# Score stacks filled by SBUF to SBUF transfers, norms folded into weights, the root on Pool, and new orders

## Chip, cores and metric

The kernel runs on all eight cores of one Trainium2 chip, each core with 4 of the 32 batch items and no traffic between cores. The time is the device time of the slowest core in microseconds (us), the median of several runs. Each core has five engines that run in order and wait for each other by semaphores: TensorE (PE, matmuls), VectorE (DVE), ScalarE (ACT), GpSimd (Pool) and SyncE (SP, which here only issues transfers), and 16 DMA engines.

## What is computed

Eight layers in a row on x (32 x 112 x 256, float32), with a context of 375 tokens. Attention has 16 heads of 16:

```
L0   xn = layer_norm(x);   q = xn@Wq+bq; k = context@Wk+bk; v = context@Wv+bv
     out = softmax(q k^T * 16**-0.5) v;  x = x + out@Wo + bo      # weights rounded to three values
L1S  xn = rmsnorm(x, w1);  self attention with an input mask;   x = x + ...
L1C  cross attention to the context with an input mask;         x = x + ...
MOE  shared FFN + top 2 of 8 expert FFNs (all 9 computed)
L2   cross attention, context normalised too;  then F2: x + gelu(y@w1+b1)@w2+b2
L3S  causal self attention;  L3C  cross attention;  F3: FFN
```

## The kernel before

A core handles its layers in two groups, L0 L1S L1C and L2 F2 L3S L3C F3, with the nine expert passes between them. Work is cut into units, one batch item in one layer: group 0 has units 0 to 11 (L0.0 is unit 0, L1S starts at 4, L1C at 8), group 1 units 0 to 19. A cross attention unit has 375 keys (376 columns with padding), a self attention unit 112.

Each engine's program is a list of steps written out in `ORDERS`; `S7.2` is piece 7 of step S of unit 2. An engine runs its list in order and waits at each step for its inputs, so a step that waits holds up all that stands behind it. The steps that matter here: `STAT` normalises x (DVE) and adds the output bias (Pool); `XT` transposes it and splits it into a high and a low part (every product is computed as three products of such parts, `split_product`); `K`, `V`, `Q` are the projections (PE), `KL`, `QS`, `QH`, `QL` the DVE steps that make the parts of k and q (`kHL`, `qHL`); `S` the scores, whose row maxima DVE takes piece by piece; `NM` and `NMS` transpose the negated maxima and put them into `qS`; `T` the transposed scores with the maxima in them, `exp` by ACT into `P`; `AV`, `BT`, `BR`, `BN`, `OT`, `OL`, `O` the output; `OX` adds it to x, and `RS` is the next norm's factor: two moments and then a root by bit guess and three Newton rounds, nine or ten tiny DVE instructions a unit.

The score matmuls read two stacks, `kS` and `qS` (line L1305). A stack holds, for a pair of heads, 64 rows per head: the 16 rows of the maxima or ones, and k high, k high, k low against q high, q low, q high (16 rows each; zeros in `qS` where the maxima come later). So one matmul gives the split product. Both exist twice, for even and odd units. They are filled through DRAM: `KD` and `QD` (L859) write the parts to `k_scratch` and `q_scratch` with four transfers each, and when these have landed `KR` (L869, L871) and `QR` (L879, L881) read them into 32, 16 or 48 rows of the stack, four transfers each. The reads also wait until the `T` steps of the unit two before (`t_psum`) have read the stack. All are issued by SP, in the order of its list.

`root_step` and `rstd_steps` (L242 to L268) are the root; `READ_BY` says which signal frees a PSUM bank.

## Time and profile before

| | us |
|---|---|
| median of 3 runs (lowest, highest) | 871.35 (867.67, 898.58) |
| the profiled execution, its own time | 867.95 |
| its span on the slowest core, from the first instruction to the last | 866.2 |
| spans of the eight cores | 849.9 to 866.2 |
| mean granted TensorE clock of the cores | 0.883 to 0.899 |

The profile is that of core 3, the slowest. The span is 1.75 us shorter than the execution, and the execution 3.4 us shorter than the median. The granted clock is a share of 2.4 GHz; its two levels are 1.0 and 0.5 (1.2 GHz).

### The profile page before, as it was taken

How to read it: one execution, taken by the hardware profiler on the slowest of the kernel's cores; microseconds unless marked ns; L12 is line 12 of the kernel's file. 1: busy time of each engine (PE TensorE's matmuls, PEld its weight loads, DVE VectorE, ACT ScalarE, POOL GpSimd, SP SyncE). 2: the span in 40 equal slices, each digit the busy share in tenths (PEclk: the TensorE clock that was granted, in tenths of full speed). 3: DMA queues.
4: the chain of work that ended last, by engine and by line, in shares of the span. 5: the costliest groups of instructions: out<-in, count | busy, mean ns of one | idle time of the engine just before them, and what ended most of it. 6: DMA issues, size and time to landing. Idle time of an engine off the chain costs nothing. (4 is left out here: it accounts for less than half of the span.)

```text
span 866.2 us, 15895 instructions; the slowest of 8 cores (849.9 to 866.2 us)
## 1 busy us (share of the span) xinstructions
PE 712.8 (82%) x5746; PEld 622.2 (72%) x5746; DVE 541.9 (63%) x1571; ACT 433.8 (50%) x935; POOL 83.7 (10%) x82
## 2 busy tenths in 40 slices
PE   0549889887889849999999995787889898698786
PEld 0547678776777639998999994666668877576575
DVE  5636667565778576655557436566758547586673
ACT  3324547342455446555554444564675356365673
POOL 4420100012120000000000002200001002110010
PEclk9967979666999869999999998799989769897899
DMA  5686643348765023333442103987201536866300
GB/s 162 209 159 151 141 76 82 99 88 175 167 156 128 14 65 118 115 99 116 115 115 98 50 1 93 214 177 171 49 2 58 120 84 133 162 122 155 74 2 22
DMA packets 87149, 93.89 MB, mean 108 GB/s; under 512 B 56488, under 2 KB 81440, under 8 KB 83616
## 3 DMA queue, kind: packets, MB, share of 16 engines
q1 hardware_dynamic: 86096, 91.87, 44.8%
q8 instruction: 47, 0.77, 0.4%
q10 hardware_dynamic: 976, 1.00, 0.4%
q14 instruction: 30, 0.25, 0.1%
HBM read 72.50 MB, written 20.35 MB: 107 GB/s over the span
## 5 line engine op out<-in xcount | busy, mean ns | idle before, releaser
L1305 PE MATMUL psum<-kS,qS 128*112 128x376 f32 (+1 forms) x384 | 125.7, 400 | 54.7 <-DMA qS<-q_scratch 32.4
L1305 PEld LDWEIGHTS psum<-kS,qS 128*112 128x112 f32 x384 | 68.7, 211 | 80.3 <-DMA qS<-q_scratch 34.5
L1331 PE MATMUL psum<-qS,kS 128*125 128x224 f32 (+1 forms) x448 | 96.1, 317 | 9.5 <-DVE qS L1120 3.8
L1331 PEld LDWEIGHTS psum<-qS,kS 128*125 128x125 f32 (+1 forms) x448 | 76.2, 203 | 26.2 <-DVE qS L1120 8.5
L1104 DVE TENSOR_REDUCE L2mx<-psum 112x1 f32<-112x375 f32 x128 | 66.2, 542 | 39.9 <-PE psum L1305 38.4
L181 PE MATMUL psum<-MOEw2H,MOEhH 128*112 128x256 f32 x288 | 81.2, 282 | 3.8 <-DVE x_all L1567 3.8
L181 PE MATMUL psum<-MOEw2L,MOEhH 128*112 128x256 f32 x288 | 80.9, 281 | 0.0
L181 PE MATMUL psum<-MOEw2H,MOEhL 128*112 128x256 f32 x288 | 80.8, 281 | 0.0
L1000 ACT ACTIVATE L2P<-psum 125x448 f32<-125x448 f32 (+1 forms) x112 | 57.0, 544 | 35.5 <-PE psum L1331 23.4
L1471 ACT ACTIVATE MOEhf<-psum 128x448 f32<-128x448 f32 x72 | 39.9, 554 | 68.9 <-PE psum L181 65.0
L1000 ACT ACTIVATE L0P<-psum 125x448 f32<-125x448 f32 (+1 forms) x112 | 57.0, 545 | 28.1 <-PE psum L1337 20.2
L1100 DVE CUSTOM_DVE_ANT_0 L0junk<-psum,L0mb 112x112 f32<-112x112 f32 (+1 forms) x128 | 47.2, 404 | 21.2 <-PE psum L1305 20.9
L1579 DVE TENSOR_TENSOR MOEhL<-MOEhf,MOEhH 128x448 fp32r<-128x448 f32 x72 | 44.2, 622 | 25.8 <-ACT MOEhH L1471 25.8
L181 PE MATMUL psum<-MOEhnH,MOEw1H 128*128 128x448 f32 x144 | 54.1, 375 | 4.6 <-DVE MOEhnL L1511 4.6
L181 PEld LDWEIGHTS psum<-MOEw2H,MOEhH 128*112 128x112 f32 x288 | 50.5, 175 | 4.8 <-DVE x_all L1567 4.7
L181 PE MATMUL psum<-MOEhnL,MOEw1H 128*128 128x448 f32 x144 | 53.7, 373 | 0.0
L181 PE MATMUL psum<-MOEhnH,MOEw1L 128*128 128x448 f32 x144 | 53.5, 372 | 0.0
L181 PEld LDWEIGHTS psum<-MOEw2L,MOEhH 128*112 128x112 f32 x288 | 50.5, 175 | 0.2
L181 PEld LDWEIGHTS psum<-MOEw2H,MOEhL 128*112 128x112 f32 x288 | 50.4, 175 | 0.0
L1104 DVE TENSOR_REDUCE L0mx<-psum 112x1 f32<-112x375 f32 x64 | 33.4, 542 | 26.4 <-PE psum L1305 25.6
L906 POOL TENSOR_TENSOR x_all<-x_all,row 112x256 f32<-112x256 f32 x24 | 25.4, 1057 | 178.9 <-DVE L2xn L1057 174.5
L1471 ACT ACTIVATE MOEhH<-psum 128x448 fp32r<-128x448 f32 x72 | 39.7, 551 | 0.0
(266 smaller groups left out, 1857.1 us busy)
## 6 DMA issues: line engine op xcount, KB each, us to landing
kS<-k_scratch SPq DMA_DIRECT2D x32, 376.0 KB, 7.3
w1f<-ffn_w_dram SPq DMA_DIRECT2D x9, 1024.0 KB, 8.4
w2f<-ffn_w_dram SPq DMA_DIRECT2D x9, 1024.0 KB, 5.4
qS<-q_scratch SPq DMA_DIRECT2D x48, 168.0 KB, 3.5
k_scratch<-L0kHL SPq DMA_DIRECT2D x32, 188.0 KB
kS<-k_scratch SPq DMA_DIRECT2D x32, 188.0 KB, 8.2
k_scratch<-L2kHL SPq DMA_DIRECT2D x32, 188.0 KB
attn_w<-attn_w_dram SPq DMA_DIRECT2D x5, 1024.0 KB, 5.2
```

The lines of the kernel that those rows point to most:

```text
L181: ins = pe.matmul(out, lhsT[a], rhs[b], start=first and n == 0, stop=last and n == 2)
L906: pool.tensor_tensor(x[:, un.n, :], x[:, un.n, :], y.row(m, "b2" if y.ffn else "bo", S), ALU.add)\
L1000: act.activation(P[0:y.KS, i, kt, 4 * quad:4 * quad + 4, :], PS[0:y.KS, k % 2, 0:4 * S].rearrange("p (j s) -> p j s", j=4), ACT.Exp)\
L1100: ins = dve.tensor_tensor_reduce(out=junk[:, k % 2, j * y.KEYS:(j + 1) * y.KEYS], in0=sc, in1=mb[:, un.par, 0:y.KEYS], scale=1.0, scalar=- ...
L1104: ins = dve.reduce_max(mx[:, h:h + 1], sc, AX.X)
L1305: ins = pe.matmul(PS[0:S, 2 + k % 2, n * y.KP:(n + 1) * y.KP], qS[:, un.par, h // 2, h % 2, :], kS[:, un.par, h // 2, 0:y.KP], start=n == ...
L1331: ins = pe.matmul(PS[0:y.KS, k % 2, 2 * S * n:2 * S * (n + 1)], kS[:, un.par, j, kt * y.KS:(kt + 1) * y.KS], qS[:, un.par, j, :, :], start ...
L1471: ins = act.activation(dst, PS[:, k % 4, 0:TOK], ACT.Silu)
L1579: dve.tensor_tensor(hT[1][:, k, :], hf[:, k % 2, :], hT[0][:, k, :].bitcast(F32), ALU.subtract)\
```

## The change

- The DRAM scratch goes. `KA`, `KB`, `QA`, `QB` copy each part of `kHL` and `qHL` (both now double) from its 128 partitions into 16 rows of the stack, one transfer per half of the heads and slot: six for k and six for q, and `QZ` writes zeros from SBUF into two places. The high parts (`KA`, `QA`) wait for `k_sb` and `q_hi` alone. All of them wait for `t_psum` of the unit two before. The heads are reordered in the weights (`by_half`) so that 16 consecutive rows match.
- The norm's gain and the scale 1/4 are multiplied into the weights' parts, and the norm's bias becomes a bias of q, k, v and of the output row: new steps `BQ`, `BO` (PE) and `BC`, `BW` (DVE), once a layer. With that `XT`, `OT` and `C` are one ACT instruction each rather than four, four and two; q is split straight from PSUM (`QH` goes to ACT where there is no mask).
- `RT`: the root is two Pool instructions (`pow`). `NMS`, one copy by DVE and one by ACT before, is two copies by ACT.
- All ten lists of `ORDERS` are new.

```diff
@@ layers, sync
-                elif st in ("KD", "QD"):
...
-                    what, scratch, kept, width = (("k", t["k_scratch"][un.par], kHL, y.KP) if st == "KD" else
-                                                  ("q", t["q_scratch"][un.par, :, 1:], qHL, S))
-                    sp.wait_ge(*sg.after(what + "_lo", un))
-                    if before:
-                        sp.wait_ge(*sg.after(f"{what}_stacked{un.par}", before))
-                    for part in range(2):
-                        for c in range(C):
-                            sp.dma_start(scratch[8 * c:8 * c + 8, part, :, 0:width],
-                                         kept[:, part, c, 0:width].bitcast(F32))\
-                              .then_inc(sg[f"{what}_kept{un.par}"], 16)
...
+                elif st == "QZ":
...
+                        sp.dma_start(qS[64 * b:64 * b + 16, un.par, :, b, :].bitcast(F32),
+                                     m["zeros"][:, :].unsqueeze(1).broadcast_to([16, H // 2, S]))                          .then_inc(sg[f"q_stacked{un.par}"], 16)
+                elif st in ("KA", "KB", "QA", "QB"):
...
+                    what, high = st[0].lower(), st[1] == "A"
+                    kept, stack, width = (kHL, kS, y.KP) if what == "k" else (qHL, qS, S)
+                    halves = (k,) if what == "k" and y.cross else range(2)
+                    sp.wait_ge(*sg.after({"KA": "k_sb", "KB": "k_lo", "QA": "q_hi", "QB": "q_lo"}[st], un, k + 1))
+                    if before:
+                        sp.wait_ge(*sg.after("t_psum", before))
+                    for b in halves:
+                        source = kept[:, un.par, 0 if high else 1, b, 0:width].bitcast(F32)
+                        for slot in ((1, 2) if what == "k" else (1, 3)) if high else ((3,) if what == "k" else (2,)):
+                            rows = stack[64 * b + 16 * slot:64 * b + 16 * slot + 16, un.par]
+                            place = rows[:, :, 0:width] if what == "k" else rows[:, :, b, :]
+                            sp.dma_start(place.bitcast(F32), source).then_inc(sg[f"{what}_stacked{un.par}"], 16)
@@ layers, gpsimd
+                if st == "RT":
...
+                    pool.tensor_scalar(m["root"][:, 1, cols], var, EPS, 1.0, ALU.add, ALU.mult).then_inc(sg["var_eps"], 1)
+                    pool.wait_ge(*sg.after("var_eps", un))
+                    pool.tensor_tensor(m["rs"][:, cols], m["root"][:, 1, cols], m["power"][:, :], ALU.pow)\
+                        .then_inc(sg["rstd"], 1)
@@ layers, scalar
-                    for dst in (xT, xH):
-                        for c in range(C):
-                            ins = act.activation(dst[:, c, :], PS[:, BANK[st, k, un.g], c * S:(c + 1) * S],
-                                                 ACT.Identity, bias=0.0 if y.rms else y.col(m, "b", c),
-                                                 scale=y.col(m, "g", c))
-                    ins.then_inc(sg["xt_sb"], 1)
+                    act.activation(xH[:, :, :], PS[:, BANK[st, k, un.g], 0:C * S].rearrange("p (c s) -> p c s", c=C),
+                                   ACT.Identity).then_inc(sg["xt_sb"], 1)
+                elif st == "QH":
...
+                    act.wait_ge(*sg.after("b_col", Unit(group, un.g - un.n)))
...
+                    for c in range(C):
+                        ins = act.activation(qHL[:, un.par, 0, c, :], PS[:, BANK["Q", 0, un.g], c * S:(c + 1) * S],
+                                             ACT.Identity, bias=y.bias_col(m, "bq", c))
+                    ins.then_inc(sg["q_hi"], 1)
@@ layers, tensor
+                elif st == "BO":
...
+                    for c in range(C):
+                        ins = pe.matmul(PS[0:S, b, 0:D], bvB[:, c, :], m["w"][:, O_, c, :], start=c == 0,
+                                        stop=c == C - 1)
@@ ORDERS, group 0
-        "pool": """VC0.0 STAT0.0 STAT0.1 CS0.1 STAT0.2 STAT0.3 STAT0.4 STAT0.5 CS0.2 CS0.3 STAT0.6 STAT0.7 CS0.8 STAT0.8
+        "pool": """VC0.0 CS0.1 STAT0.0 STAT0.1 STAT0.2 STAT0.3 STAT0.4 STAT0.5 CS0.2 CS0.3 RT0.0 RT0.1 STAT0.6 RT0.2 STAT0.7
```

Where instructions stand, in the order of each engine's program. First SP at unit 2 of group 0 (the third of L0; `q_lo` and `k_lo` tell that a part is made, `t_psum` that the unit two before is through with the stack). Before:

```order
L859 DMA k_scratch<-L0kHL 8x16x376 [waits k_stacked0,k_lo]
L859 DMA k_scratch<-L0kHL 8x16x376 x3
L879 DMA qS<-q_scratch 48x8x112 [waits t_psum,q_kept0]
L881 DMA qS<-q_scratch 16x8x112
L879 DMA qS<-q_scratch 48x8x112
L881 DMA qS<-q_scratch 16x8x112
L869 DMA kS<-k_scratch 32x8x376 [waits t_psum,k_kept0]
L871 DMA kS<-k_scratch 16x8x376
L869 DMA kS<-k_scratch 32x8x376
```

and now:

```order
L873 DMA qS<-L0qHL 16x8x112 [waits t_psum,q_lo]
L873 DMA qS<-L0qHL 16x8x112
L873 DMA kS<-L0kHL 16x8x376 [waits t_psum,k_lo] x2
L873 DMA kS<-L0kHL 16x8x376 [waits t_psum,k_sb]
L873 DMA kS<-L0kHL 16x8x376
L873 DMA kS<-L0kHL 16x8x376 [waits t_psum,k_sb]
L873 DMA kS<-L0kHL 16x8x376
L873 DMA qS<-L0qHL 16x8x112 [waits t_psum,q_hi]
L873 DMA qS<-L0qHL 16x8x112 x3
L856 DMA qS<-zeros 16x8x112 [waits t_psum]
L856 DMA qS<-zeros 16x8x112
```

Eight transfers stood behind `t_psum`, four ahead of it; now all fourteen stand behind it.

Second PE, where the scores of unit 2 begin among the transposed scores of unit 1 (L1305 and L1386 are `S`, L1331 and L1412 are `T`). Before:

```order
L1331 MATMUL psum<-qS,kS 125x224 [waits p_exp]
L1331 MATMUL psum<-qS,kS 125x224
L1331 MATMUL psum<-qS,kS 125x224 [waits p_exp]
L1331 MATMUL psum<-qS,kS 125x224
L1305 MATMUL psum<-kS,qS 112x376 [waits s_max,k_stacked0,q_stacked0]
L1305 MATMUL psum<-kS,qS 112x376 [waits s_max]
```

and now:

```order
L1412 MATMUL psum<-qS,kS 125x224 [waits p_exp]
L1412 MATMUL psum<-qS,kS 125x224
L1386 MATMUL psum<-kS,qS 112x376 [waits s_max]
L1386 MATMUL psum<-kS,qS 112x376 [waits s_max,k_stacked0,q_stacked0]
L1412 MATMUL psum<-qS,kS 125x224 [waits p_exp]
L1412 MATMUL psum<-qS,kS 125x224
```

Six of unit 1's twelve `T` pieces stood ahead of unit 2's first score piece and the last behind its sixth; now five stand ahead, and the last stands behind the tenth of sixteen.

Third DVE and Pool at the root after unit 0 (L1104 and L1162 are score maxima of unit 2). DVE before:

```order
L247 TENSOR_SCALAR root<-mv 112x1
L1104 TENSOR_REDUCE L0mx<-psum 112x1
L1195 SCALAR_TENSOR_TENSOR root<-mv,root 112x1
L1104 TENSOR_REDUCE L0mx<-psum 112x1
L249 TENSOR_SCALAR root<-root 112x1
L1104 TENSOR_REDUCE L0mx<-psum 112x1
L251 TENSOR_SCALAR root<-root 112x1
L1104 TENSOR_REDUCE L0mx<-psum 112x1
L255 SCALAR_TENSOR_TENSOR root<-root 112x1
L1104 TENSOR_REDUCE L0mx<-psum 112x1
L258 SCALAR_TENSOR_TENSOR root<-root 112x1
```

DVE now, and Pool now:

```order
L304 BN_STATS xst<-x_all 112x6
L1162 TENSOR_REDUCE L0mx<-psum 112x1 x2
L1173 TENSOR_SCALAR nmx<-L0mx,L0amb 112x2x8
L1162 TENSOR_REDUCE L0mx<-psum 112x1 x2
L305 BN_AGGR mv<-xst 112x2
L1162 TENSOR_REDUCE L0mx<-psum 112x1
L1251 SCALAR_TENSOR_TENSOR root<-mv 112x1
```

```order
L898 CAST cH<-ctx 128x2x375 [waits v_psum,k_psum,ctx_in1]
L900 TENSOR_TENSOR cL<-ctx,cH 128x2x375 [waits c_hi]
L884 TENSOR_SCALAR root<-root 112x1 [waits rstd_step]
L886 TENSOR_TENSOR rs<-root,power 112x1 [waits var_eps]
L884 TENSOR_SCALAR root<-root 112x1 [waits rstd_step]
L886 TENSOR_TENSOR rs<-root,power 112x1 [waits var_eps]
```

The nine root instructions between the maxima are gone from DVE; Pool takes them up as two, behind the context split of unit 3.

## Rows read from the trace of the kernel before

**Rows 1.** The page: the span, and PE's busy time, share and instructions.
```profile
span 866.2 us, 15895 instructions; the slowest of 8 cores (849.9 to 866.2 us)
...
PE 712.8 (82%) x5746; PEld 622.2 (72%) x5746; DVE 541.9 (63%) x1571; ACT 433.8 (50%) x935; POOL 83.7 (10%) x82
```

**Rows 2.** Busy time by stretch: both layer groups, experts, L1S, L3S; header names the columns.
```profile
core 3: us, PE busy (x) PEld busy (x) DVE busy (x) ACT busy (x) POOL busy (x), PEclk, DMA share, GB/s
28.00:308.00 280.00, 232.77 (x2032) 196.33 (x2032) 180.46 (x685) 126.29 (x314) 31.87 (x28) 0.83 0.56 127
318.00:527.00 209.00, 196.04 (x1318) 187.45 (x1318) 117.83 (x229) 106.44 (x178) 0.39 (x1) 0.97 0.29 92
527.00:866.20 339.20, 279.84 (x2378) 235.24 (x2378) 219.33 (x597) 188.88 (x430) 38.90 (x36) 0.87 0.48 104
140.00:223.00 83.00, 71.28 (x584) 61.67 (x584) 52.31 (x269) 35.85 (x97) 9.75 (x8) 0.73 0.52 119
680.00:743.00 63.00, 51.72 (x419) 45.17 (x417) 37.22 (x110) 30.32 (x73) 8.12 (x7) 0.82 0.56 114
```

**Rows 3.** Waits, total us, times, longest; PE's and VectorE's.
```profile
DVE L2mx L1104 <- PE psum L1305: 38.4, 37, 5.6
PE psum L1305 <- DMA qS<-q_scratch: 32.4, 9, 10.7
```

**Rows 4.** Waits of the queue SyncE issues from.
```profile
SPq L876 <- PE psum L1331: 17.0, 4, 9.1
```

**Rows 5.** SyncE's queue in order of time, first unit of L0.
```profile
34.20 3.72 SPq L859 DMA_DIRECT2D k_scratch<-L0kHL  x4
38.16 3.31 SPq L859 DMA_DIRECT2D q_scratch<-L0qHL  x4
...
51.04 0.43 SPq L879 DMA_DIRECT2D qS<-q_scratch  x1
```

**Rows 6.** PE in order of time, the first score matmul of L0's first unit.
```profile
61.64 0.66 PE L1305 MATMUL psum<-kS,qS 128*112 128x376 f32 x1 [10.70 <-DMA qS<-q_scratch]
```

**Rows 7.** SyncE's queue, the first stack transfer of L0's third unit.
```profile
84.03 0.32 SPq L879 DMA_DIRECT2D qS<-q_scratch  x1
```

**Rows 8.** PE: first unit's last transposed score matmuls; third unit's first score matmul.
```profile
83.14 0.43 PE L1331 MATMUL psum<-qS,kS 128*125 128x224 f32 x2
...
97.42 0.57 PE L1305 MATMUL psum<-kS,qS 128*112 128x376 f32 x2 [2.80 <-issue]
```

**Rows 9.** k's four stack transfers of a unit of L1C: 32 rows, then 16 rows.
```profile
L869 SPq DMA_DIRECT2D kS<-k_scratch x2: 308/368/429, 268.4 to 269.3; - x2
...
DMA to landing us min/median/max: 4.7/6.0/7.2
L871 SPq DMA_DIRECT2D kS<-k_scratch x2: 448/448/449, 268.8 to 269.8; - x2
...
DMA to landing us min/median/max: 5.7/7.0/8.3
```

**Rows 10.** L1S's first unit: first stack transfer, and the first score matmul.
```profile
132.12 0.31 SPq L879 DMA_DIRECT2D qS<-q_scratch  x1
...
138.68 0.87 PE L1305 MATMUL psum<-kS,qS 128*112 128x112 f32 x7 [0.66 <-DMA kS<-k_scratch]
```

**Rows 11.** Groups of instructions: busy us, mean ns of one, idle before.
```profile
L1013 ACT ACTIVATE qS<-psum 16x448 fp32r<-16x448 f32 x48 | 25.7, 536 | 18.6 <-PE psum L1315 17.6
...
L957 ACT ACTIVATE L2xT<-psum,col 128x112 f32<-128x112 f32 x40 | 15.6, 441 | 10.2 <-PE psum L1219 10.2
...
L1120 DVE CAST qS<-psum 16x448 fp32r<-16x448 f32 x48 | 29.1, 607 | 13.1 <-PE psum L1315 12.6
...
L255 DVE SCALAR_TENSOR_TENSOR root<-root 112x1 f32<-112x1 f32 x84 | 19.0, 226 | 1.6
...
L906 POOL TENSOR_TENSOR x_all<-x_all,row 112x256 f32<-112x256 f32 x24 | 25.4, 1057 | 178.9 <-DVE L2xn L1057 174.5 <-DVE L0xn L1057 4.4
...
L411 POOL MEMSET cL<- 128x2 f32 x1 | 0.1, 101 | 0.0
```

More of the change, by code:

```diff
@@ L87, in col, with by_norm, gain, bias_col @@
         return m["col"][:, at:at + 1]
+    def by_norm(self, i):
+        return i == 0 or (i in (1, 2) and (self.ctx_ln or not self.cross))
+    def gain(self, m, i, c):
+        at = COLS[self.name + "g"] + c
+        return (m["col"] if i else m["quart"])[:, at:at + 1]
+    def bias_col(self, m, p, c):
+        if p == "bq" or (p == "bk" and self.bias and self.by_norm(1)):
+            return m["bias"][:, self.index, ("bq", "bk").index(p), c:c + 1]
+        return self.col(m, p, c)
     def row(self, m, p, n):
@@ L837, in _ @@
                         sp.wait_ge(*sg.after("w_lo", un.before(B)))
+                        if un.before(B).layer.bias:
+                            sp.wait_ge(*sg.after("r_psum", Unit(group, un.g - un.n - B)))
                     if y.ffn:
@@ L905, in _ @@
                         pool.wait_ge(*sg.after("xn", un))
+                        if not y.ffn:
+                            pool.wait_ge(*sg.after("r_set", Unit(group, un.g - un.n)))
                         pool.tensor_tensor(x[:, un.n, :], x[:, un.n, :], y.row(m, "b2" if y.ffn else "bo", S), ALU.add)\
@@ L925, in _ @@
                     staged, hi, _ = wide_weight(which, half)
-                    act.activation(hi, staged, ACT.Identity).then_inc(sg["fw_hi"], 1)
+                    act.activation(hi, staged, ACT.Identity, bias=0.0,
+                                   scale=y.col(m, "g", half) if which == "w1" else 1.0).then_inc(sg["fw_hi"], 1)
                 elif st == "HS":
@@ L1026, in _ @@
                 elif st == "HB":
                     dve.wait_ge(*sg.after("ht_psum", un, k + 1))
+                    dve.wait_ge(*sg.after("b_col", Unit(group, un.g - un.n)))
                     if prev:
@@ L1128, in _ @@
+                    if un.back(1, lambda z: z.in_mask):
                         dve.wait_ge(*sg.after("q_lo", prev))
[L1129 to L1137 removed]
@@ L1229, in _ @@
                                   c == 0, c == C - 1).then_inc(sg["h_psum"], 1)
+                elif st == "BQ":
+                    if y.ffn:
+                        pe.wait_ge(*sg.after("w_in", un, 16))
+                    elif y.index:
+                        pe.wait_ge(*sg.after("w_in", un))
+                    b = take(st, k, un)
+                    if y.ffn:
+                        flat = m["w"][:, :, :, :].rearrange("p i c d -> p (i c d)").rearrange("p (a b) -> p a b", a=C)
+                        parts = [flat[:, :, n * 128:(n + 1) * 128] for n in range(HC)]
+                    else:
+                        parts = [m["w"][:, i, :, n * 128:(n + 1) * 128] for i in (Q_, K_, V_) if y.by_norm(i)
+                                 for n in range(C)]
+                    for n, part in enumerate(parts):
+                        for c in range(C):
+                            ins = pe.matmul(PS[:, b, n:n + 1], part[:, c, :], y.col(m, "b", c), start=c == 0,
+                                            stop=c == C - 1)
+                    ins.then_inc(sg["b_psum"], 1)
+                elif st == "BO":
+                    pe.wait_ge(*sg.after("b_col", un))
+                    b = take(st, k, un)
+                    for c in range(C):
+                        ins = pe.matmul(PS[0:S, b, 0:D], bvB[:, c, :], m["w"][:, O_, c, :], start=c == 0,
+                                        stop=c == C - 1)
+                    ins.then_inc(sg["r_psum"], 1)
                 elif st == "HT":
```

560 lines of the change are left out of this document (288 added, 272 removed).

## The prediction

> **What bounds the kernel now.** I read the page first: PE is busy 712.8 of 866.2 us [rows 1], so 153 us are idle, and no other engine is near its limit. The windows then say where: the experts' stretch runs at 94% PE and clock 0.97, while the two layer groups have 47 idle us of 280 and 59 of 339, at clocks of 0.83 and 0.87 [rows 2]. The change touches only the groups. Next the waits: PE's longest with one cause is for the stack transfers, 32.4 us in 9 places, one of 10.7; DVE waits 38.4 us on PE's scores in L2 alone; SP's queue stands 17.0 us in 4 places for `T` [rows 3, 4]. Last, in order of time, what a unit waits for. In L0's unit 2 the last `T` of unit 0 ends at 83.57; its first read of scratch is issued at 84.03; its first score matmul starts at 97.42 [rows 7, 8], although PE had `T` and `S` of unit 1 to do meanwhile. So a cross unit's scores start some 13.8 us after the `T` of the unit two before, and those 13.8 are transfers. In L1S the like takes 6.6 us from first issue to first score [rows 10]. PE fills nearly all of it with another unit's work, so this loop, two stacks deep, sets the pace in about 12 of the 24 attention units, and the arithmetic chain from x to `QL` sets it in the others.
>
> **The change part by part**, against the profiled execution of 867.95 us (span 866.2 and 1.75 around it). It was 3.4 us faster than the median of the runs; I take the same difference off both.
>
> *The first units of the groups.* DRAM staging goes. In unit 0 of L0 eight writes are issued from 34.20 to 41.5, the first `qS` read goes out at 51.04, and the first score comes at 61.64 after 10.70 us of waiting for it [rows 5, 6]. Now high parts may go at once, and nothing goes twice. New in the way: `FL` moved behind, so its cover is gone only if it is late itself, which is far off (priced 0). **−9** (0 to −10.7).
>
> *Other waits of PE ended by a transfer:* 32.4 − 10.7 = 21.7 us in 8 places [rows 3]. These are cross units whose own low parts came last, plus the start of L2; the hop through DRAM was last there, and the `T` bound or `QL` is late next. **−12** (0 to −21.7).
>
> *Cross units bound by `T`.* Eight transfers stood behind `t_psum`; now 14 do, each into 16 rows: six of k and eight for q. For the price of one: in L1C k's four transfers, issued at 268.4, 268.8, 269.3 and 269.8, land 4.7, 5.7, 7.2 and 8.3 us later, so at 273.1, 274.5, 276.5 and 278.1, the 16-row ones (188 KB) adding 1.4 and 1.6 us, the 32-row one (376 KB) 2.0 [rows 9]. So a transfer of half the bytes into half the rows costs 0.75 of the large one. The first took 4.7, so 2.7 of it is start. A load is now 2.7 + 6 x 1.6 + 8 x 0.49 (57 KB at that rate) = 16.2 us against 13.8, +2.4 each. Twelve cross units have a unit two before; I take 8 as bound so: **+19**. Both ends: if only the issue interval counts (448 ns in the same rows, say 0.5; 2.7 + 14 x 0.5 = 9.7) it is −4.1 each; if each k transfer cost the 32-row one's 2.0 and q's in proportion, +6 each: −33 to +48 for 8.
>
> The landings show 16 rows drawing 118 to 134 GB/s against 188 for 32 rows [rows 9]. The Trainium skill speaks against this change in the same direction: the page "SBUF — State Buffer", section "Door 1: The DMA port swizzle (why `[64,N]` ≈ `[32,N]`)", has 16 partitions reach four ports of sixteen, 104 GB/s at 1 MiB. By it (an estimate) one k transfer is 1.8 us, and the load 17.5 rather than 16.2; the row is a little faster.
>
> *Self units.* All transfers are small now: 2.7 + 14 x 0.49 = 9.6 us if bound by `T`, against 6.6 [rows 10]. Units bound by their low parts lose the write to scratch and its landing: eight writes took 7 us to issue for a cross unit [rows 5], and 8 or more of the reads now go ahead of `QL`. +3 for about four units, −5 for about four of the rest (a part of it hidden): **−5** (+16 to −24).
>
> *DVE's relief.* `NMS` by DVE is 29.1 us, the root steps 252 x 0.226 = 57 for all 28 units (some 50 of them in the groups), q's splits some 13 [rows 11]: 90 us of the 400 DVE is busy in the groups [rows 2]. DVE is busy 65% of them and often waits for PE itself [rows 3], so most is off the path; what counts is a score maximum that no longer queues behind nine root steps, and `T` with it. I take a sixth: **−15** (0 to −60).
>
> *The chain of a unit.* `XT` and `OT` become one ACT instruction for four: −3 x 0.44 each [rows 11]. `NMS` on ACT alone: a second copy behind the first, +0.54 twice. The root: nine steps, 2.0 us, against two on Pool. A `pow` stands nowhere in the trace; bounds are a Pool memset of 2 columns, 0.10, and `STAT`'s add over 256 columns, 1.06; it has one column, so I take 0.4 each, −1.2. Net −2.7 a unit, worth anything only where x's chain is last, at some 3 or 4 layer borders: **−9** (0 to −18). Pool runs in order: `RT0.0` and `RT0.1` stand behind the split of unit 3's context, and `STAT` behind them; `STAT` waits for DVE 178.9 us in all [rows 11], so Pool is early, and I price that at 0 (+4 if the split of 375 columns is late at one border).
>
> *Order.* Unit 1's last `T` stands behind unit 2's tenth score piece instead of the sixth. SP has all 14 transfers of unit 3 queued behind that `T`. A pair of such matmuls is 0.43 to 0.57 us [rows 8]: four pieces **+2** (0 to +8). *Layer set-up* (`BQ`, `BO` on PE, `BC`, `BW` on DVE, gains in the weights) lies beside other work but in L0, where nothing hides it: **+3** (0 to +8). *Clock.* PE's half clock in L1S (0.73) and L3S (0.82) goes with gaps: 71.28 of 83 and 51.72 of 63 us busy [rows 2]. Shorter gaps give back part of it: **−5** (0 to −20).
>
> Sum: −9 −12 +19 −5 −15 −9 +2 +3 −5 = −31. The execution would be 837, the median **840**; 820 to 857 with the terms half off.
>
> **The rivals.**
>
> *A, the loads are cheap.* Transfers into different groups of 16 rows run beside each other, and only their issue counts: 9.7 us instead of 16.2. For it: 14 targets in eight row groups, all within one queue; in rows 9 the landings overlap the issues [rows 9]. Against: there each small transfer added 1.4 to 1.6 us though its neighbours had other rows. Twelve units by −4.1 are −49, but the groups have 106 idle PE us in all [rows 2], of which the other terms take half, so I take −20 in place of +19: the sum is −70, and execution 798, median **801**. A rule that says otherwise stands in the Trainium skill, "SBUF — State Buffer", "Can I just issue two DMAs to hit both halves?": two at once to partitions 0 and 64 gain 6%, as they serialise. By that rule A falls and the load stays near the forecast's.
>
> *B, slower: fourteen 16-row transfers as the new pace.* Price: the load takes 19.8 us in all 12 cross units, 6 more than now, as when each 16-row k transfer costs the 32-row one's 2.0 and each q one 0.63. For it: all six k transfers now wait for the `T` of the unit two before, four DRAM writes no longer run ahead of it, and eight cores load at once. Then PE idles ahead of S(n), the next `T` ends later by the same, and nothing catches up: +6 x 12 = +72 in place of +19, so +22 in all, and a median of **893**. It decides from the load that uses up the other terms' 50 us in 12 units, 4.2 more than now, so 18.0 us; slower by 2% it is from 19.4.
>
> *C, the relief is off the path.* DVE, the chain and the clock give nothing (+29), for PE's row of waits names transfers first and DVE's own are waits for PE [rows 3]. Then median **869**: no difference.
>
> **How the numbers follow.** Forecast 0.50; A 0.20; B 0.10; C 0.20. What a measurement here can tell from no change is about 2%: 17.4 us, so faster means under 853.9 and slower above 888.8. The forecast's own range is 820 to 857, nine tenths of it faster; A is all faster; C is all within, with an edge to either side; B is two thirds slower, and C's and the forecast's tails add some. So faster 0.67, same 0.21, slower 0.12. The range takes in A's centre and C and leaves out B and the far half of A: 800 to 882.
>
> **What the profile after would show.** Right: the first score of L0 at about 52; no `DMA` wait of PE over 5 us there; from the last `T` of unit n − 2 to the first score of unit n 15 to 17 us in L1C and L3C, and 9 to 10 in L1S; DVE's busy time down by some 90; PE's by under 10; `RT` at 0.3 to 0.5 us an instruction. Forecast wrong for A: loads of 10 us and PE idle with no transfer named. Wrong for B: SP's waits on `t_psum` small and PE's on transfers over 80 us. Wrong for C: DVE's busy time down and PE's idle time in the groups unchanged at about 100. What would break all of it: a `pow` of several us, with x's chain late at every unit, or a clock that falls where PE now has gaps it had not.

## The result and the profile after

The changed kernel takes 875.33 us (median of ten runs, 871.85 to 878.81) where the kernel before takes 869.27: a ratio of 1.0063, interval 1.0035 to 1.0090. So it is slower by 0.6%, within the 2% that count as no difference. Forecast were 840, a gain of 31 us, and a range of 800 to 882. Some executions of every kernel run in a slower state, at a lower clock on half of the cores; times are medians of all runs, ratios are of the others alone.

The page of the profile after, its slowest core (it answers to [rows 1]):

```profile
span 871.4 us, 15888 instructions; the slowest of 8 cores (859.7 to 871.4 us)
...
PE 705.4 (81%) x5890; PEld 640.0 (73%) x5890; DVE 476.2 (55%) x1259; ACT 417.5 (48%) x848; POOL 101.0 (12%) x139
...
L1386 PE MATMUL psum<-kS,qS 128*112 128x376 f32 (+1 forms) x384 | 127.2, 405 | 93.3 <-DMA qS<-L0qHL 33.8
```

VectorE lost 66 us and PE 7, yet the span grew by 5. PE now sits idle 93.3 us ahead of the score matmuls, where the same group (L1305) showed 54.7 before.

The windows, to be held against [rows 2] (both groups; the experts):

```profile
28.00:308.00 280.00, 220.76 (x2046) 193.78 (x2045) 154.69 (x560) 125.99 (x282) 37.85 (x50) 0.84 0.57 92
318.00:527.00 209.00, 198.15 (x1331) 190.11 (x1330) 115.25 (x225) 103.47 (x174) 1.78 (x2) 0.97 0.28 88
527.00:870.00 343.00, 280.19 (x2493) 250.40 (x2493) 179.32 (x418) 171.91 (x373) 48.41 (x66) 0.85 0.47 74
```

In the groups the transfer engines are as busy as before (0.57 and 0.47 against 0.56 and 0.48) for 28% to 29% fewer bytes a second (92 and 74 against 127 and 104 GB/s).

PE's waits for the stacks (to [rows 3], where nine took 32.4; a tenth, for `kS`, took 0.7):

```profile
PE psum L1386 <- DMA qS<-L0qHL: 33.8, 8, 8.0
PE psum L1386 <- DMA qS<-zeros: 24.1, 6, 6.7
PE psum L1386 <- DMA kS<-L2kHL: 19.4, 2, 13.7
PE psum L1386 <- DMA qS<-L2qHL: 11.0, 3, 5.3
```

That is 88.3 us in 19 places: 19 of 24 attention units start with PE waiting for their own load. VectorE, which was to be relieved, waits in turn for PE's scores, in group 1 for 75.5 us where [rows 3] had 38.4:

```profile
DVE L2mx L1162 <- PE psum L1386: 75.5, 51, 14.4
```

One such loop in order of time, unit 10 of group 0 (the third of L1C). The last `T` matmul of unit 8, all of SyncE's issues for unit 10, and the first score matmul:

```profile
238.53 0.46 PE L1412 MATMUL psum<-qS,kS 128*125 128x224 f32 x2
```

```profile
239.25 3.76 SPq L873 DMA_DIRECT2D kS<-L0kHL  x6
243.07 1.28 SPq L856 DMA_DIRECT2D qS<-zeros  x2
244.45 3.73 SPq L873 DMA_DIRECT2D qS<-L0qHL  x6
```

```profile
254.81 0.97 PE L1386 MATMUL psum<-kS,qS 128*112 128x376 f32 x2 [5.43 <-DMA qS<-L0qHL]
```

`T` ends at 239.0, the score comes 15.8 us later, and PE idles for the last 5.4 of them. For L1S's first unit the time of [rows 10], from the first transfer's issue to the first score, reads 10.6 instead of 6.6.

**Where the time went**, stage by stage. Each stage runs from its first score matmul to the next stage's (L1C and L2 to their last `T`, L3C too), in the profiled execution of each kernel; the later columns belong to experiments below.

| us | before | after | b_direct | a_third | a_short | a_qfirst |
|---|---|---|---|---|---|---|
| start | 61.6 | 46.2 | 65.5 | 48.2 | 47.2 | 47.2 |
| L0 | 77.1 | 83.7 | 91.3 | 70.0 | 76.3 | 68.8 |
| L1S | 84.5 | 72.4 | 94.9 | 69.0 | 64.2 | 72.4 |
| L1C | 81.2 | 96.9 | 74.0 | 86.8 | 86.4 | 86.3 |
| experts, to L2's first score | 253.1 | 258.0 | 256.3 | 258.2 | 259.4 | 252.9 |
| L2 | 78.7 | 91.9 | 81.8 | 95.2 | 83.4 | 84.4 |
| F2, L3S | 107.0 | 96.1 | 101.0 | 99.0 | 93.5 | 93.8 |
| L3C | 84.3 | 89.2 | 85.8 | 88.5 | 78.0 | 84.3 |
| end | 38.7 | 37.0 | 38.9 | 38.0 | 38.7 | 38.0 |
| span | 866.2 | 871.4 | 889.5 | 852.9 | 827.1 | 828.1 |

Neighbouring stages have to be added up before they are read, as the new orders also move work across their borders. L1S and L1C before, then after:

```profile
138.70:223.20 84.50, 72.78 (x598) 63.17 (x598) 53.44 (x278) 37.15 (x100) 9.75 (x8) 0.74 0.51 118
223.20:304.40 81.20, 71.36 (x704) 58.59 (x702) 58.74 (x227) 41.06 (x99) 7.97 (x6) 0.94 0.50 108
```

```profile
129.90:202.30 72.40, 57.60 (x506) 52.26 (x506) 39.30 (x211) 30.55 (x71) 13.08 (x16) 0.76 0.48 95
202.30:299.20 96.90, 77.89 (x761) 68.76 (x761) 55.11 (x197) 45.74 (x98) 10.93 (x14) 0.85 0.50 66
```

L1S holds 92 matmuls fewer than before and L1C 57 more, so L1S's 12.1 us less and L1C's 15.7 more are in part the same work in another row; together the two took 165.7 us and take 169.3. By such sums the start and L0 gained 8.8 us and the end 1.7, while L1S with L1C lost 3.6, the stretch up to L2's first score 4.9, and L2 to L3C 7.2. Ahead of L2's first score PE waits 13.7 us for k's last transfer of unit 0, which comes amid weights and contexts.

The scores of unit n begin one **load** after the last `T` of unit n − 2, and that `T` ends an **offset** after the scores of unit n − 1 began; load plus offset is the pace. For unit 10 after: 15.8 + 9.3 = 25.2 us; before: 15.6 + 4.2 = 19.8. Over the twelve cross units that have a unit two before, the loads add up to 214 us before and 206 after, the offsets to 27 and 56: the pace grew by 22 us in sum, though the loads did not. Just ahead of these twelve first scores PE idled 29 us before and 59 after. Load and offset are a way to add the time up; whether either can be shortened by itself is what the experiments ask.

### The profile page after: what moved, and what is told of

Same layout as the page of the kernel before. It is cut to its first block and busy times, and to the rows that moved or that the text cites. A ratio compares the mean times of both kernels' runs of the same rounds, so it can differ in the third digit from the quotient of the medians.

```text
span 871.4 us, 15888 instructions; the slowest of 8 cores (859.7 to 871.4 us)
## 1 busy us (share of the span) xinstructions
PE 705.4 (81%) x5890; PEld 640.0 (73%) x5890; DVE 476.2 (55%) x1259; ACT 417.5 (48%) x848; POOL 101.0 (12%) x139
## 5 line engine op out<-in xcount | busy, mean ns | idle before, releaser
L1386 PE MATMUL psum<-kS,qS 128*112 128x376 f32 (+1 forms) x384 | 127.2, 405 | 93.3 <-DMA qS<-L0qHL 33.8
L1386 PEld LDWEIGHTS psum<-kS,qS 128*112 128x112 f32 x384 | 72.7, 222 | 109.5 <-DMA qS<-L0qHL 36.1
L1162 DVE TENSOR_REDUCE L2mx<-psum 112x1 f32<-112x375 f32 x128 | 66.0, 544 | 76.1 <-PE psum L1386 75.5
L1412 PE MATMUL psum<-qS,kS 128*125 128x224 f32 (+1 forms) x448 | 96.3, 319 | 4.6 <-ACT qS L1025 2.0
L1412 PEld LDWEIGHTS psum<-qS,kS 128*125 128x125 f32 (+1 forms) x448 | 81.0, 211 | 13.1 <-ACT L2P L1012 3.3
L1657 DVE TENSOR_TENSOR MOEhL<-MOEhf,MOEhH 128x448 fp32r<-128x448 f32 x72 | 44.2, 623 | 24.8 <-ACT MOEhH L1551 24.8
L1162 DVE TENSOR_REDUCE L0mx<-psum 112x1 f32<-112x375 f32 x64 | 32.7, 542 | 34.6 <-PE psum L1386 34.3
L1025 ACT ACTIVATE qS<-psum 16x448 fp32r<-16x448 f32 x48 | 25.3, 527 | 42.7 <-PE psum L1396 42.4
```

The costliest lines, as they stand in the source:

```text
L1025: act.activation(qS[0:16, un.par, 4 * k:4 * k + 4, 0, :], PS[0:16, BANK["NM", k, un.g], 0:S].unsqueeze(1).broadcast_to([16, 4, S]), ACT.Id ...
L1162: ins = dve.reduce_max(mx[:, h:h + 1], sc, AX.X)
L1386: ins = pe.matmul(PS[0:S, 2 + k % 2, n * y.KP:(n + 1) * y.KP], qS[:, un.par, h // 2, h % 2, :], kS[:, un.par, h // 2, 0:y.KP], start=n == ...
L1412: ins = pe.matmul(PS[0:y.KS, k % 2, 2 * S * n:2 * S * (n + 1)], kS[:, un.par, j, kt * y.KS:(kt + 1) * y.KS], qS[:, un.par, j, :, :], start ...
L1657: dve.tensor_tensor(hT[1][:, k, :], hf[:, k % 2, :], hT[0][:, k, :].bitcast(F32), ALU.subtract)\
```

## The experiments

Kernels whose name begins with a_ start from the changed kernel, those with b_ from the kernel before. Ratios are to the kernel before on the same chip, with the 95% interval; the changed kernel has 1.0063.

### Is it TensorE's order? a_tfirst, b_tfirst

```diff
@@ ORDERS, L0, pe (of many such)
-            T5.9 S0.10 S1.10 BT0.8 S2.10 T6.9 T7.9 S3.10 S4.10 K0.11 T8.9 T9.9 S5.10 XT0.11 S6.10 T10.9 K1.11 T11.9 S7.10
+            T5.9 S0.10 T6.9 T7.9 T8.9 T9.9 T10.9 T11.9 S1.10 BT0.8 S2.10 S3.10 S4.10 K0.11 S5.10 XT0.11 S6.10 K1.11 S7.10
```

> The changed kernel with one edit: on TensorE the transposed score pieces of a unit are moved ahead of the next unit's score pieces as far as their inputs allow (and on ScalarE the exponentials with them). Theory 'load plus offset': a cross unit's scores start one load (about 16 us, 14 transfers) after the last T of the unit two before, and that T ends an offset after the previous unit's scores began, so the pace per unit is load plus offset. The edit takes the offset from some 8 us to 3 in the nine places, so the time falls by 20 to 40 us, to 835 to 855. Theory 'load only': what stands in TensorE's order does not matter as it is busy in between, the load is what became longer; time within 5 us of the changed kernel's 875. Theory 'PE bound': T bunched together waits for ScalarE's exponentials; slower by 5 to 15.

> The kernel before with the same edit of TensorE's and ScalarE's order (all cross units but the second of L3C). Its offsets are smaller, 6 us in the mean, and its loads 14 us. 'Load plus offset': offset down to about 2, so 10 to 20 us faster than before, 850 to 860. 'Load only' or 'PE bound': no change or a few us slower.

Measured: 878.86 us, 1.013 (1.0065 to 1.019), and 884.99, 1.021 (1.016 to 1.026). Nothing is gained and the second is clearly slower: the first theory's price for this edit was wrong in both. In a_tfirst the offsets of the twelve units fell from 56 to 18 us in sum and their loads grew from 206 to 245, so the pace is the same to 0.1 us. In b_tfirst the offsets fell from 27 to 9 and the loads grew from 214 to 247. For unit 11 of a_tfirst the `T` of unit 9 now ended 10.8 us ahead of q's low part (251.2 and 262.0), and the load became 19.3: there the projections, which stand late too, were the last to come. In L0 of b_tfirst the offsets fell to 2.8 and 0.2, and the loads went from 13.8 and 13.5 to 17.9 and 20.7. Moving one kind of piece uncovered the next.

### Is it the weights in the queue? a_weights

```diff
@@ ORDERS, L0 and L2, sp
-QA0.0 QB0.0 FL0.1 QA0.1 QB0.1 WL0.4 CL0.3 KB0.1 KA0.1 KA1.1 KB1.1 ML0.6
+QA0.0 QB0.0 QA0.1 QB0.1 CL0.3 KB0.1 KA0.1 KA1.1 KB1.1 FL0.1 WL0.4 ML0.6
-KA1.0 WL0.4 CL0.12 QA0.1 QB0.1 KA0.1 KB0.1 KB1.1 KA1.1 CL0.13
+KA1.0 QA0.1 QB0.1 KA0.1 KB0.1 KB1.1 KA1.1 WL0.4 CL0.12 CL0.13
```

> The changed kernel with one edit: the 2 MB of FFN weights in L0 and the 1 MB of F2's weights with a context in L2 are issued behind the second unit's stack transfers instead of ahead of them, and the steps that split them are later by as much. In the changed kernel unit 0's last k transfer in L2 takes 16.4 us and unit 1's scores start 20 us after unit 0's. If the transfer engines are what the first units wait for, the first scores of L2 come at about 549 instead of 557 and unit 1's of L0 at 62 instead of 72, and the time falls by 6 to 12 us. If the T of unit 0 or the arithmetic is last, it stays within 3 us.

Measured: 882.26, 1.016 (1.012 to 1.021), slower than the changed kernel. L2's second unit did start 7.0 us earlier (571.3 for 578.3), but the third came at 609.3 instead of 601.8: F2's weights and their split, which the next transfers stand behind, were now late. L2's first score came no earlier (258.0 us after the end of group 0 in both), and in L0 the second unit still began 25.9 us after the first, not 16: neither of the expected gains came.

### What is a transfer worth by itself? a_alone

Behind the last layer this kernel issues transfers with nothing else running.

```diff
@@ build, behind the last layer
+                for slot in (1, 2, 3):
+                    for b in range(2):
+                        sp.dma_start(k_place(b, slot), kp).then_inc(alone["c"], 16)
+                done("c", 6)
+                for n in range(4):
+                    sp.dma_start(t["k_alone"][n], kp).then_inc(alone["d"], 16)
...
```

> The changed kernel, and behind its last layer, with nothing else running, transfers by themselves: a whole load of 14; one k transfer; six k transfers with the two heads in turn; four writes of 188 KB to DRAM; four reads as in the kernel before (two into 32 rows, two into 16); six reads from DRAM into 16 rows each; four SBUF to SBUF copies from 128 into 128 rows of the same bytes; six k transfers with three issued by SyncE and three by ScalarE; eight q transfers. If the 16 target rows limit a transfer: 1.6 us for each k transfer wherever it comes from, a load of about 15 us, and no gain by a second queue. If the SBUF source or the queue limits it: reads from DRAM into 16 rows under 1.2 us each, and the two queues together finish six in under 7 us instead of 12. The copies of 128 rows: 1.6 us each if the SBUF source is the limit, under 1 us if the target rows are.

Its time, 950.63 us, has some 75 us of these transfers in it. The first is a whole load of 14; the next begins when it has landed, 15.2 us later:

```profile
869.17 3.72 SPq L260 DMA_DIRECT2D kS<-w1f  x6
884.38 0.55 SPq L265 DMA_DIRECT2D kS<-w1f  x1
```

So a load takes in the kernel (15.8) about what it takes alone. The other rows are the issues (count, and min/median/max ns), their starts, and behind each the time to landing; in order: six k transfers (188 KB each, which is 192.5 thousand bytes), four writes to DRAM, two reads into 32 rows and the two into 16 behind them, six reads into 16 rows, four copies from 128 into 128 rows, three k transfers by SyncE and three by ScalarE, eight of q.

```profile
L269 SPq DMA_DIRECT2D kS<-w1f x6: 551/585/592, 888.1 to 891.2; - x6
DMA to landing us min/median/max: 4.0/6.6/8.8
L272 SPq DMA_DIRECT2D k_alone<-w1f x4: 342/435/447, 900.0 to 901.3; - x4
DMA to landing us min/median/max: 1.9/2.1/2.2
L275 SPq DMA_DIRECT2D kS<-k_alone x2: 332/374/415, 903.5 to 903.9; - x2
DMA to landing us min/median/max: 3.8/4.7/5.5
L278 SPq DMA_DIRECT2D kS<-k_alone x2: 417/418/419, 904.3 to 904.8; - x2
DMA to landing us min/median/max: 6.6/6.9/7.3
L282 SPq DMA_DIRECT2D kS<-k_alone x6: 302/418/420, 912.1 to 914.3; - x6
DMA to landing us min/median/max: 3.7/6.5/8.7
L286 SPq DMA_DIRECT2D w2f<-w1f x4: 528/587/600, 923.0 to 924.9; - x4
DMA to landing us min/median/max: 2.2/2.3/2.3
L289 SPq DMA_DIRECT2D kS<-w1f x3: 600/606/685, 927.2 to 928.5; - x3
DMA to landing us min/median/max: 4.1/7.3/9.0
L300 ACTq DMA_DIRECT2D kS<-w1f x3: 619/670/700, 927.2 to 928.6; - x3
DMA to landing us min/median/max: 5.6/7.9/9.4
L293 SPq DMA_DIRECT2D qS<-w1f x8: 551/583/586, 938.0 to 942.4; - x8
DMA to landing us min/median/max: 2.3/2.3/2.4
```

Last landing less first landing gives the rate. Six k transfers: from 892.1 to 900.0, so 1.6 us each and 11.9 for all. From DRAM into the same 16 rows: 915.8 to 923.0, 1.4 to 1.5 each. The same bytes into 128 rows land 2.3 us after each issue, no slower than they are issued (0.6). So the 16 target rows limit a k transfer, hardly its source. The way before takes 8.6 us for k (903.5 to 912.1), 3.3 less than six transfers, but needs the writes first. Two queues finish six in 10.8 us (927.2 to 938.0) instead of 11.9. That is 9%: the two queues share what limits them. The Trainium skill has 6% for two transfers at once to partitions 0 and 64 ("SBUF — State Buffer", "Can I just issue two DMAs to hit both halves?"), and these rows agree in kind. By the 104 GB/s that the Trainium skill measured for 16 partitions ("SBUF — State Buffer", "Door 1: The DMA port swizzle (why `[64,N]` ≈ `[32,N]`)") a k transfer would take 1.85 us (an estimate); these rows show 1.58, or 122 GB/s.

### Is it the wait behind T? a_third, a_short

```diff
@@ a_third: a third kS and qS in group 0
-        self.par = len(self.kin) % 2
+        self.par = len(self.kin) % 2
+        self.stacks = 3 if group[0].name == "L0" else 2
+        self.si = len(self.kin) % self.stacks
...
-                y, before = un.layer, un.back(2)
+                y, before = un.layer, un.back(un.stacks)
@@ a_short: k's high part into one slot
-                        for slot in ((1, 2) if what == "k" else (1, 3)) if high else ((3,) if what == "k" else (2,)):
+                        if what == "k" and high and before:
+                            slots = (1,)
```

> The changed kernel with a third pair of stacks in the first layer group (L0, L1S, L1C): unit n's transfers wait for the T of unit n - 3 instead of n - 2; group 1 is as it was. Theory 'the load behind T sets the pace': in L1C PE waits 24.0 us for stack transfers in four places and runs at a clock of 0.85; these waits fall to under 6 us, L1C takes some 82 us instead of 96.9, L0 some 6 less, and the whole 15 to 25 us less: 850 to 860. Rival 'the transfers themselves are too many': 15 us of transfers a unit plus contexts and weights fill the queue whatever they wait for; less than 5 us gained. Rival 'PE order': 0.

> The changed kernel with two of the six k transfers of a unit left out (the second copy of k's high part, from the third unit of each group on), so that the stack keeps older rows there: it leaves out work. A load bound by T is 3.3 us shorter, 12.3 instead of 15.6. 'The load behind T sets the pace': ten cross units by 3.3 us: 25 to 33 us faster than the changed kernel, 842 to 850. 'PE or the arithmetic takes over at once': under 12 us faster.

Measured: a_third 850.84, 0.977 (0.969 to 0.985), 24 us under the changed kernel, all of it in group 0, which ended at 274.0 instead of 299.2 (in this execution the later stages gave some 7 us back); a_short 829.14, 0.950 (0.943 to 0.957), 46 us under it. The rival "too many transfers" falls: the same 14 went through. a_third's L1C takes 86.8 us against the 82 expected, and PE still waits up to 7.1 us ahead of a first score there. a_short came out better than expected. In a_short the loads read 12.2, 12.5 (L1C), 12.1, 12.3 (L2) and PE's waits 46.3 us, not 88.3:

```profile
PE psum L1390 <- DMA qS<-L0qHL: 17.5, 8, 4.2
PE psum L1390 <- DMA kS<-L2kHL: 14.5, 2, 12.6
PE psum L1390 <- DMA qS<-zeros: 9.1, 5, 3.6
PE psum L1390 <- DMA qS<-L2qHL: 5.2, 2, 2.9
```

3.3 us off each load are worth 46, more than the 25 to 33 expected for ten units: the four cross layers gave 37.6, as much as 3.3 in 11.4 of the twelve units, and L1S, F2 and L3S, whose self units have two small transfers fewer, gave 10.8. Over the twelve cross units the loads fell from 206 to 171 us and the offsets from 56 to 51. The clock moves too. L1C, with the same 761 matmuls, at 0.85 in the changed kernel's row above, here first of a_short, then of a_third:

```profile
187.70:274.10 86.40, 78.12 (x761) 68.66 (x761) 55.12 (x197) 45.65 (x98) 10.92 (x14) 0.89 0.44 62
```

```profile
187.20:274.00 86.80, 76.57 (x761) 67.25 (x761) 55.05 (x197) 45.60 (x98) 10.93 (x14) 0.89 0.51 73
```

### What is the transport alone? b_direct, b_dthird, a_dram, a_mixed

```diff
@@ b_direct: kernel before, SyncE (KD, QD gone; kHL, qHL double; heads reordered)
+                    sp.wait_ge(*sg.after(what + "_lo", un))
+                    if before:
+                        sp.wait_ge(*sg.after("t_psum", before))
+                    for b in range(2):
+                        for slot in range(0 if what == "q" else 1, 4):
...
@@ a_dram: changed kernel, SyncE's list
-            KA0.10 KA1.10 KB0.10 KB1.10 QZ0.10 QA0.10 QB0.10
+            KD0.10 QD0.10 KR0.10 QR0.10
```

> The kernel before with one part of the change alone: SBUF to SBUF transfers in place of the way through DRAM (14 a unit, all behind T of the unit two before, at the places in SyncE's list where the reads stood; heads reordered to match). Norms, root, NMS and the four other orders stay as before. Theory 'starts and self units gain, cross units lose': first score of L0 at 50 to 54 instead of 61.6, loads in the cross units 16 us instead of 13.7; net within 8 us of before. Rival 'transport is the whole loss': 15 to 30 us slower than before, and the rest of the change won that back. Rival 'transport gains': 5 to 15 us faster, and the loss came from the new orders.

> The kernel before with SBUF to SBUF transfers (alone 891) and a third pair of stacks in the first group. 'T and the load set the pace in any order': L0 and L1S, 14 and 10 us longer than before in that run, come back, 20 to 30 us less: 861 to 871. 'That loss came from low parts that are late in these orders': under 8 us less.

> The changed kernel with the way through DRAM put back (four writes, then eight reads into 32, 16 or 48 rows, only the reads behind T), all else as changed: folded norms, Pool root, ScalarE alone for NMS, new orders. Reads of k alone take 8.6 us against 11.9 for six SBUF to SBUF transfers, so a load bound by T is 3 to 4 us shorter, in about ten units. Theory 'transport costs what the rest gains': L1C and L2 come back to about 82 us each, the starts of the groups lose 10 each and the self layers 3 each; 845 to 860, faster than both. Rival 'the rest of the change is worth nothing here': 866 to 872, as the kernel before. Rival 'new orders cost': over 872.

> As the last, but the first two units of each group and all self attention units keep the SBUF to SBUF transfers, and only the twelve cross units with a predecessor go through DRAM. 'Transport': has the better way in each place, 835 to 850, some 10 us under the kernel with DRAM everywhere. 'Worth nothing': 866 to 872.

Measured: b_direct 890.59, 1.021 (1.013 to 1.030); b_dthird 849.14, 0.980 (0.974 to 0.987); a_dram 939.48, 1.078 (1.069 to 1.087); a_mixed 901.01, 1.035 (1.025 to 1.045). The transport alone costs 20 us, within the 15 to 30 of the rival expectation and against the favoured one, and a third stack takes 41 back, 11 more than the upper figure expected. b_direct loses in L0 and L1S (14 and 10 us), at clocks of 0.78 and 0.65, and wins 7 in L1C (L0, L1S, L1C):

```profile
65.50:156.80 91.30, 69.24 (x575) 56.65 (x575) 51.77 (x137) 37.35 (x89) 2.48 (x2) 0.78 0.45 66
156.80:251.70 94.90, 82.44 (x598) 73.24 (x598) 53.65 (x275) 35.96 (x96) 9.75 (x8) 0.65 0.36 76
251.70:325.70 74.00, 69.04 (x705) 55.93 (x702) 58.65 (x227) 40.88 (x99) 7.97 (x6) 0.98 0.60 83
```

In L0 the loads of units 2 and 3 grew from 13.8 and 13.5 to 16.9 and 18.2 us, and PE's idle time ahead of them by 7.8. In L1S the same 598 matmuls as before kept PE busy 82.4 us instead of 72.8, at a clock of 0.65 instead of 0.74: nearly all of that stage's loss. In L1C PE does not idle ahead of any unit's first score, where the changed kernel idles 5.2 to 8.0 us, although the loads of units 10 and 11 are the same (15.6 and 15.1 against 15.8 and 15.8): the old orders leave PE enough to do. The stage's 74.0 us against 96.9 is no measure of that, as the old orders do more of L1C's work within L1S; L1S and L1C together take 168.9 us here and 169.3 in the changed kernel.

The two kernels with a third stack in group 0, 849.14 with the rest of the kernel before and 850.84 with the rest of the change, are not told apart. With two stacks the rest of the change (orders, folded norms, root and `NMS` together) is worth the 15 us between b_direct and the changed kernel; with three nothing is left of it. A third stack under the way through DRAM was not run, so how much of its 41 us belongs to the new transport alone is open.

a_dram and a_mixed missed badly, by 79 and 51 us over the upper figures. SyncE's queue shows what comes last, L1C's unit 9 in a_dram:

```profile
240.45 3.34 SPq L856 DMA_DIRECT2D q_scratch<-L0qHL  x4
243.89 0.37 SPq L867 DMA_DIRECT2D kS<-k_scratch  x1
```

The new orders make q's low part 6 us after that `T` (240.4 and 234.6), which direct transfers hide behind k's and DRAM can't: a write and its landing come first, so the loads of units 9 to 11 are 20.5 to 21.4 us. So these two say what DRAM costs in orders laid out for direct transfers; they don't price the transport by itself.

### The root: a_rootdve, b_rootpool

```diff
@@ a_rootdve: VectorE's list; the reverse in b_rootpool
-            RS0.3 HB1.5 XL0.6 RS1.3 W3.8 OX0.4
+            RS0.3 HB1.5 XL0.6 RS1.3 RS2.3 W3.8 RS3.3 OX0.4 RS4.3 RS5.3 RS6.3 RS7.3 RS8.3 RS9.3
@@ both: def rstd_steps
-    return ["x_stats", "x_moments"] + ["mean_sq"] * rms
+    return (["x_stats", "x_moments", "var_eps"] + ["mean_sq"] * rms + ["half_var", "guess"]
+            + (["square_by_var", "root"] * NEWTONS)[:-1] + ["last_root"])
```

> The changed kernel with the root back on VectorE: nine steps of some 0.2 us a unit between the other steps instead of two on Pool (0.19 and 0.55 us). Theory 'relief is off the path': within 4 us of the changed kernel's 875. Rival 'relief counted and was eaten by the loads': 8 to 20 us slower, 883 to 895.

> The kernel before with the root on Pool alone (two instructions for nine of VectorE's, Pool's list arranged to fit). Putting it back on VectorE in the changed kernel cost 12 us. If that is the worth of VectorE's nine steps in the chain of x: 8 to 12 us faster than before here too. If it was only VectorE's list of that one kernel: within 4 us.

Measured: a_rootdve 887.05, 1.020 (1.013 to 1.028), 12 us over the changed kernel; b_rootpool 875.04, 1.0054 (1.0017 to 1.0092), 4.5 over the kernel before. On Pool the root helps the new orders and not the old, where 8 to 12 us faster or no change had been expected. Of a_rootdve's loss 4.2 us lie between group 0's last `T` and the experts' first matmul (14.3 and 10.1), 2.4 further in the stretch up to L2's first score, and 6.6 in F2, L3S and L3C; the cross loops of group 0 don't feel it (L1C 95.6 and 96.9).

### High parts early: a_late

```diff
-                    sp.wait_ge(*sg.after({"KA": "k_sb", "KB": "k_lo", "QA": "q_hi", "QB": "q_lo"}[st], un, k + 1))
+                    sp.wait_ge(*sg.after({"KA": "k_lo", "KB": "k_lo", "QA": "q_lo", "QB": "q_lo"}[st], un, k + 1))
```

> The changed kernel, but the high parts' transfers also wait for the low parts, so none goes out early. With the transport alone in the kernel before's orders L0's first score came at 65.5 instead of 46.2. 'Early high parts make the start': first score of L0 some 8 us later, L2's 3 later, self units 2 each; 12 to 22 us slower, 887 to 897. 'The T of the unit two before hides it': within 5 us of 875.

Measured: 887.23, 1.023 (1.015 to 1.030), 12 us over the changed kernel. L0's first score moved by 2.9 us, not 8, and F2 with L3S took 107.8 instead of 96.1. So most of the start's 15 us has another source. The traces point to SyncE's new list, which no run tested by itself: in b_direct, with direct transfers and the old list, 2 MB of FFN weights and 1 MB of the next layer's stand ahead of unit 0's transfers, behind these the masks of two more units wait until 48.9 for their buffers, and unit 0's first transfer is issued at 50.6 instead of 31.5.

### A better version: a_qthird, a_qfirst

```diff
@@ a_qthird on a_third: a third qS in group 1 as well
+        self.qi = len(self.kin) % 3
@@ a_qfirst on that, ORDERS, L2, sp (each unit from the third on)
-            QZ0.13 QB0.13 QA0.13 KB0.13 KA0.13 KB1.13 KA1.13 WL0.16 KB0.14 KA0.14 KA1.14 KB1.14 QB0.14 QZ0.14 QA0.14
+            QZ0.13 QA0.13 QB0.13 KB0.13 KA0.13 KB1.13 KA1.13 WL0.16 QZ0.14 QB0.14 QA0.14 KB0.14 KA0.14 KA1.14 KB1.14
```

> The changed kernel with three pairs of stacks in the first group, as in the run that took 851, and in the second group a third stack for q alone (no room for k's): there k's six transfers wait for the T of the unit two before, q's eight for that of the unit three before. 'The load behind T sets the pace': a load of L2 and L3C bound by T shrinks from 15.6 to about 12.5 us, two in L2 and four in L3C, so 10 to 18 us less than 851: 833 to 841. If the queue's total is what counts: 851 within 4.

> As the run with a third q stack in the second group too (845), and there SyncE issues q's eight transfers ahead of k's six, from the third unit on. In that run q's transfers stood behind k's in the queue and so behind the same T, and L2's loads stayed at 16 us. Now only k's six wait for T: loads of L2 and L3C of some 12.3 us, as in the run with two k transfers left out, whose L2 and L3C together were 20 us shorter. So 15 to 22 us less than 845: 823 to 830. If q's low part comes so late that k's transfers stand behind it: no gain.

Measured: a_qthird 845.37 (840.98, 841.34, 849.41 and 885.49), 0.970 (0.961 to 0.980), not told apart from a_third; L2's loads stayed at 15.7 and 16.2, as q stood behind k. a_qfirst **833.49**, 0.962 (0.956 to 0.969): the loads of L2 became 13.0 and 12.3. In L3C it worked in part: the loads read 24.8, 16.3, 18.6 and 11.7, and the time stays 3.5 us above the 823 to 830 expected. It is the fastest complete kernel of the study, 36 us under the median of the kernel before and 42 under the changed one. PE's waits there:

```profile
PE psum L1395 <- DMA qS<-L0qHL: 25.0, 8, 6.7
PE psum L1395 <- DMA kS<-L2kHL: 18.6, 2, 14.2
PE psum L1395 <- DMA qS<-zeros: 1.7, 1, 1.7
```

## Why the prediction was wrong

The forecast was −31 us and the result is +6. By its own steps:

- **What bounds the kernel: the first step that failed.** The loop (load behind the `T` of the unit two before) was the right place: a_third and a_short moved the time by 24 and 46 us through it. What failed is "PE fills nearly all of it with another unit's work". The terms took 21 us off PE's 32.4 us of waits for transfers and put at most 19 on, some 30 us; measured were 88.3, in 19 units. Ahead of the twelve cross units' first scores alone PE idles 59 us instead of 29.
- **The transport's terms: −7 forecast, +20 measured.** The parts were −9 −12 +19 −5, and b_direct, which has the transport alone, gives +20: 27 of the 37 us of the miss. A third stack takes it back, so it comes about through the wait behind `T`.
- **Cross units bound by `T`, +19, and other waits, −12.** The price of a load held: 16.2 forecast, 15.8 measured, 15.2 alone. (The forecast's rates count a KB as 1024 bytes in one place and as 1000 in the other: its 118 to 134 GB/s are 120 to 137.) "I take 8 as bound" did not. I took 13.8 from one unit, in which [rows 8] show PE's last wait as issue and not as a transfer. In the kernel before five of the twelve loads are 12.7 to 14.7 us, and these grew by 2.7 in the mean, as forecast; the other seven, 15.6 to 24.8, were bound otherwise and shrank by 21 us in sum.
- **Order, +2.** I priced one unit's four pieces. The offsets of the twelve units grew by 29 us in sum, and this more than the loads is where their pace went. It is not shown that the place of `T` does this by itself: a_tfirst took 38 us off the offsets and 38 came back in the loads. Moving the projections with it wasn't tried, nor the orders without the folded norms, so what the orders cost is open.
- **First units, −9.** L0's first score came 15.4 us earlier, for another reason than the hop through DRAM, as the traces have it: the weights' place in the queue. L2's first score gained nothing (+4.9 from the end of group 0), where I had put its start into the −12.
- **Self units, −5.** L1S, F2 and L3S took 23 us less, but work had left these stages, so the term can't be read from them. a_late, whose orders are the changed kernel's, gives 11.7 back in F2 and L3S: so much are the early high parts worth there.
- **VectorE's relief, −15, and the chain, −9.** VectorE's busy time fell by 66, not 90, and it waits for PE's scores longer than before (75.5 us for 38.4). The root's part is real in the new orders (12 us) and absent in the old. A `pow` takes 0.58 us in the mean and the step ahead of it 0.24, 0.8 together as I took, though not 0.4 each.
- **The rest in sum:** −24 forecast for all but the transport, −15 from b_direct to the changed kernel, and nothing between b_dthird and a_third.
- **Clock, −5.** Group 0 rose from 0.83 to 0.84 and group 1 fell from 0.87 to 0.85. L1C fell from 0.94 to 0.85, with gaps of 5.2 to 8.0 us ahead of each unit's scores, and L1S rose from 0.74 only to 0.76.
- **The signs.** L0's first score came at 46.2, earlier than the 52 named. Loads of 15 to 17 us came in L1C's units 10 and 11 and in L3C's last, the others are 17.7 to 20.7. Of B's two signs, PE's waits of over 80 us came (88.3), and small waits of SyncE on `t_psum` did not.
- **Rivals.** A's cheap loads are refuted (15.8 us, and 9% from a second queue). B's 19.8 us came in two units of twelve (20.7 and 19.8, L1C's first two), not in all; that the transfers would leave PE idle ahead of the scores did come. C's figure, 869, is nearest, but its mechanism is not what happened: relief was worth something, and the transport's cost took it. That the measured time lies within 800 to 882 is no merit of the mechanism, as the range was drawn to take in A and C.

## What to carry to other kernels

In a loop two buffers deep, price a transfer by what stands between the release of the buffer and the next use, take it from all units and not from one, and ask whether the engine has work for that time. Load plus offset gives the pace, but a shorter offset can come back as a longer load (38 us of it in a_tfirst), so neither is a price by itself. Replacing a way through DRAM by more and narrower transfers put a cost behind the release that had stood ahead of it (+20 us); a third buffer, and issuing what has a free buffer ahead of what has not, took it back (0.962 here). When an order moves work across the borders of stages, compare sums of stages and count instructions. Of the three edits that only moved steps within an order (a_tfirst, b_tfirst, a_weights) none gained.

## What the runs showed of the hardware

- Transfers of 188 KB into 16 rows took 1.6 us each from SBUF (122 GB/s) and 1.4 to 1.5 from DRAM, one behind the other with nothing else running; the same bytes from 128 into 128 rows went at their issue interval of 0.6. The transfer engines showed the same busy share in both kernels for 92 GB/s as for 127.
- SBUF to SBUF transfers took 0.53 to 0.69 us of SyncE each to issue (a_alone; medians 0.58 to 0.61), reads from DRAM 0.30 to 0.42.
- A second queue (ScalarE's) took six such transfers from 11.9 to 10.8 us, and its issues cost that engine 0.62 to 0.70 us each.
- At L2's start, with 1 MB of weights and contexts under way, a k transfer took up to 16.4 us instead of 4 to 9; k's last transfer of unit 0 was issued at 540.7 and landed at 557.1.
